# Replanning the engines' order in a fused decoder layer, without filler matmuls between its units

## The chip, the cores and the metric

One Trainium2 chip, all 8 cores. The batch of 32 sequences is cut into 8 parts of 4, one for each core, and no core talks to another. The metric is the device time of one execution in microseconds, which is that of the slowest core.

## The reference

A layer of three parts, each followed by a residual and a LayerNorm, on `x` (32, 128, 128) with a context `ctx` of the same shape:

```python
x = _layernorm(x + mixer(x))                     # mixer(x) = x + out, see below
x = _layernorm(x + cross_attention(x, ctx, ctx))
x = _layernorm(x + ffn(x))

# mixer: RMS norm, causal depthwise convolution over 4 tokens, silu, one projection to dt, v, gate
dt    = clip(softplus(dt_raw + dt_bias), 0.001, 2);  gate = sigmoid(gate_raw)
v_in  = rope(v) * dt                             # then sums with decay exp(-dt) within chunks of 32,
final = scan_in_chunks(v_in, -dt)                # carried from chunk to chunk
out   = (head_mix(final) * gate) @ out_proj_w
# cross attention: 16 heads of 8, keys and values from ctx
scores = Q @ K.T / sqrt(8)                       # only the 32 largest of the 128 in each row stay
context = softmax(top_32(scores)) @ V;  out = context @ Wo + bo
# ffn: 128 -> 512 -> 128, inputs, weights and hidden values rounded to 8 bits
```

## The kernel before

Each core has 4 sequences of 128 tokens, tokens or channels on the 128 partitions. The mixer runs in three groups of sequences (`MIXER_GROUPS`: 0, then 1, then 2 and 3), the output part (attention's output, LayerNorm, feed-forward) in three other groups (0 and 1, then 2, then 3). Between them lies the attention in 32 units, one for two heads of one sequence (8 units a sequence).

A unit goes through all engines. TensorE makes its scores (`scores`), ScalarE copies them to SBUF (`scores_copy`, one of 8 slots). VectorE finds the 32 largest of each row in four rounds (`top.4u` to `top.4u+3`): MAX8 takes eight values, MATCH_REPLACE8 removes them, for both heads. Then GpSimd subtracts the 32nd value (`gaps`) and the largest (`falls`), TensorE turns the first (`turn_gaps`), ScalarE takes signs (`signs`), TensorE counts ties (`rank`), ScalarE makes the bar (`barred`), TensorE sums up the exponent (`weigh`, `bar_rest`), ScalarE takes the exponential (`exps`), and TensorE multiplies with the values (`times_v`). For unit 0 the scores come by a shortcut straight from the mixer's gated product (`wqc`, `kw`, `mk`, `raw_start`, `first_raw`, put together by VectorE in `first_scores`), so that its search needn't wait for the first LayerNorm and projection. The last unit's weights are made on VectorE (`probs.31`).

What sets the order: each engine executes its instructions in the order in which they are written, and waits on semaphores for the others. That order is one hand-kept list, ORDER, of names `step.n`. Every engine's program walks through the same list and takes out its own steps, so the place of a step matters only against the other steps of the same engine. Names that matter below: on TensorE `xs_turn` (turns the normalised input), `x_turn`, `ctx_turn`, `project_kv`, `project_dt`, `conv.1` (the convolution of group 1; that of group 0 is on VectorE); on ScalarE `wqc_copy`, `conv_exp`, `k_copy_low`, `dt_exp`, `oT_copy`, `sum_of_top`; on GpSimd `setup_marks`, `conv_cap`, `clip_xn`.

TensorE has three kinds of filler, matmuls whose result nobody reads or that add zeros: `warm.n` (WARM[n] of them, ahead of the first unit and, from 10 on, at the end), `idle.n` (IDLE[n], into unused columns of a PSUM bank) and `pad.n` (PAD[n], zeros added to a sum). All are 128x256 in bf16.

```python
WARM = (8, 1, 2, 2, 3, 6, 7, 5, 3, 2, 3, 18, 3, 9,)
IDLE = (9, 12, 5, 2, 6, 1, 3, 4, 1, 3, 3, 2, 5,)
PAD = (9, 4, 2, 2, 2, 6,)
```

Of the kernel before, what the change touches and what calls it, by code (L numbers as in the profile page):

```python
# [95 lines left out]
def head_masks():  # L96
# [23 lines left out]
    top.2 scores.1 conv.2 top.3 scores_copy.1 conv_sigmoid.1 top.4 gaps.0 conv_exp.2 silu.1 top.5 project_dt.1  # L120
    falls.0 scores.2 top.6 conv_cap.2 project_values.1 dt_exp.1 scores_copy.2 weigh.0 top.7 v_copy.1 dt_cap.1
    scores.3 k_copy_low.1 top.8 gaps.1 turn_gaps.0 project_gate.1 softplus.1 v_attn_copy.0 falls.1 top.9 signs.0
    rope.1 gate_exp.1 top.10 k_copy_high.1 pad.0 mixer_residual.1 rank.0 v_attn_copy.1 cum.1 scores_copy.3 vin.1
    barred.0 pad.1 scores.4 top.11 conv_sigmoid.2 cap_cum.1 bar_rest.0 top.12 ctx_turn.2 decay.1 exps.0
    scores_copy.4 silu.2 weigh.1 top.13 decays.1 ctxT_copy.2 turn_gaps.1 gate_cap.1 times_v.0 chunk_cum.1 state.1
    signs.1 chunk_decay.1 project_kv.2 top.14 chunk_exps.1 k_copy_low.2 seed.1 scores.5 carry.1 carry_cum.1
    project_dt.2 top.15 rank.1 top.16 barred.1 gaps.2 gate_sigmoid.1 top.17 idle.0 turn_gaps.2 falls.2 scores_copy.5
    bar_rest.1 signs.2 mix.1 top.18 scores.6 gaps.3 exps.1 falls.3 top.19 mx_copy.1 scores_copy.6 weigh.2 top.20
    barred.2 gated.1 rank.2 gaps.4 scores.7 top.21 project_out.1 residual.0 dt_exp.2 turn_gaps.3 mixer_sum.1
    bar_rest.2 top.22 exps.2 mixer_mean.1 dt_cap.2 mixer_spread.1 top.23 mixer_rstd.1 top.24 falls.4 signs.3  # L130
    mixer_offset.1 quantise_w1.0 top.25 x1.1 scores_copy.7 idle.1 x1_turn.1 weigh.3 top.26 x1T_copy.1 barred.3
    rank.3 project_q.1 top.27 q_copy.1 top.28 bar_rest.3 turn_gaps.4 scores.8 signs.4 top.29 project_values.2 exps.3
    top.30 scores_copy.8 weigh.4 softplus.2 scores_copy.9 rank.4 top.31 scores.9 top.32 times_v.1 times_v.2
    v_attn_copy.2 gaps.5 top.33 barred.4 times_v.3 v_copy.2 falls.5 bar_rest.4 scores.10 top.34 exps.4 turn_gaps.5
    signs.5 gaps.6 weigh.5 top.35 gaps.7 rank.5 top.36 scores_copy.10 barred.5 falls.6 scores.11 top.37
    scores_copy.11 rope.2 k_copy_high.2 idle.2 scores.12 top.38 bar_rest.5 turn_gaps.6 exps.5 project_vT.0 top.39
    scores_copy.12 project_gate.2 top.40 signs.6 weigh.6 falls.7 gate_exp.2 rank.6 gaps.8 cum.2 barred.6 scores.13
    vT_copy.0 top.41 idle.3 turn_gaps.7 cap_cum.2 bar_rest.6 times_v.4 top.42 gaps.9 exps.6 signs.7 decay.2 idle.4
    weigh.7 chunk_cum.2 top.43 rank.7 top.44 vin.2 decays.2 times_v.5 barred.7 mixer_residual.2 chunk_decay.2
    state.2 scores_copy.13 turn_gaps.8 falls.8 chunk_exps.2 exps.7 bar_rest.7 scores.14 top.45 seed.2 times_v.6  # L140
    gate_cap.2 signs.8 weigh.8 carry_cum.2 top.46 barred.8 carry.2 rank.8 fold.0 top.47 gate_sigmoid.2 turn_gaps.9
    top.48 falls.9 bar_rest.8 mix.2 exps.8 gaps.10 signs.9 top.49 weigh.9 gaps.11 rank.9 mx_copy.2 top.50
    scores_copy.14 times_v.7 barred.9 gated.2 exps.9 pad.2 bar_rest.9 top.51 turn_gaps.10 falls.10 project_out.2
    top.52 signs.10 falls.11 weigh.10 top.53 mixer_sum.2 rank.10 scores.15 barred.10 mixer_mean.2 top.54 gaps.12
    mixer_spread.2 pad.3 turn_gaps.11 bar_rest.10 ctx_copy.0 top.55 falls.12 mixer_rstd.2 top.56 exps.10 gaps.13
    signs.11 weigh.11 top.57 mixer_offset.2 rank.11 quantise_w2.0 x1.2 times_v.8 top.58 barred.11 idle.5 x1_turn.2
    scores_copy.15 bar_rest.11 turn_gaps.12 x1T_copy.2 top.59 exps.11 project_q.2 top.60 signs.12 weigh.12 q_copy.2
    top.61 rank.12 scores.16 times_v.9 top.62 times_v.10 barred.12 scores_copy.16 top.63 turn_gaps.13 inverse.0
    scores.17 top.64 signs.13 bar_rest.12 times_v.11 scores_copy.17 rank.13 top.65 falls.13 exps.12 scores.18
    barred.13 weigh.13 scores_copy.18 gaps.14 top.66 exps.13 bar_rest.13 falls.14 turn_gaps.14 top.67 scores.19  # L150
    top.68 signs.14 gaps.15 weigh.14 rank.14 barred.14 residual.1 top.69 times_v.12 falls.15 times_v.13
    scores_copy.19 top.70 gaps.16 bar_rest.14 exps.14 turn_gaps.15 scores.20 falls.16 signs.15 weigh.15 top.71
    top.72 gaps.17 rank.15 scores_copy.20 barred.15 times_v.14 scores.21 normalise.0 top.73 fold_copy.0 bar_rest.15
    turn_gaps.16 exps.15 falls.17 top.74 signs.16 idle.6 weigh.16 quantise_bias.0 rank.16 scores_copy.21 top.75
    barred.16 times_v.15 top.76 ctx_copy.1 pad.4 bar_rest.16 turn_gaps.17 inverse.1 top.77 turn_weights.0 exps.16
    normalise.1 signs.17 weigh.17 gaps.18 top.78 copy_weights.0 rank.17 falls.18 scores.22 top.79 attn_residual.0
    barred.17 top.80 gaps.19 on_turn.0 scores_copy.22 bar_rest.17 exps.17 turn_gaps.18 top.81 falls.19 signs.18
    weigh.18 gaps.20 top.82 rank.18 oT_copy.0 scores.23 barred.18 top.83 exps.18 bar_rest.18 turn_gaps.19 top.84
    attn_out.0 signs.19 weigh.19 falls.20 top.85 rank.19 barred.19 top.86 attn_sum.0 pad.5 bar_rest.19 turn_gaps.20
    times_v.16 scores_copy.23 top.87 attn_mean.0 signs.20 top.88 times_v.17 scores.24 exps.19 attn_spread.0 top.89  # L160
    weigh.20 rank.20 attn_rstd.0 times_v.18 top.90 scores_copy.24 attn_offset.0 barred.20 gaps.21 x2.0 top.91 idle.7
    bar_rest.20 idle.8 turn_gaps.21 top.92 falls.21 exps.20 scores.25 signs.21 clip_x2.0 times_v.19 top.93 weigh.21
    gaps.22 x2_round.0 rank.21 top.94 hidden_bias.0 scores_copy.25 falls.22 barred.21 xq_turn.0 exps.21 top.95
    bar_rest.21 gaps.23 turn_gaps.22 top.96 scores.26 signs.22 weigh.22 falls.23 top.97 rank.22 scores_copy.26
    barred.22 scores.27 gaps.24 top.98 xqT_copy.0 turn_gaps.23 scores_copy.27 bar_rest.22 ffn_residual.0 signs.23
    top.99 hidden.0 top.100 exps.22 scores.28 h_round.0 weigh.23 falls.24 top.101 rank.23 clip_hidden.0 times_v.20
    scores_copy.28 top.102 barred.23 scores.29 exps.23 bar_rest.23 turn_gaps.24 top.103 top.104 signs.24 idle.9
    weigh.24 rank.24 scores_copy.29 top.105 barred.24 times_v.21 times_v.22 relu.0 top.106 times_v.23 gaps.25
    bar_rest.24 turn_gaps.25 top.107 residual.2 ctx_copy.2 top.108 inverse.2 scores.30 signs.25 attn_residual.2
# [1764 lines left out]
```

How the kernel before makes its waits and increments, by code:

```python
    def wait(self, n=None):  # L199
        self.eng.wait_ge(self.sem, self.n if n is None else n)
# [32 lines left out]
def wait(eng, sem, value):  # L233
    if value > 0:
        eng.wait_ge(sem, value)
# [207 lines left out]
        @block.sync  # L444
# [6 lines left out]
            sp.dma_start(win_sb[:, :], in_proj_w[:, :]).then_inc(q["in_w_loaded"], 16)  # L451
            sp.dma_start(cst[:, :], late[:, :]).then_inc(q["late_loaded"], 16)
            sp.dma_start(wts[:, W_EARLY:], weights[:, W_EARLY:]).then_inc(q["w_loaded"], 16)
            sp.dma_start(x_sb[:, others, :], x_v[:, others, :]).then_inc(q["x_loaded"], 16)
            sp.dma_start(ctx_sb[:, others, :], ctx_v[:, others, :]).then_inc(q["ctx_loaded"], 16)
            sp.dma_start(w1_sb[:, :, :], w1.rearrange("(c p) d -> p c d", c=FC)).then_inc(q["ffn_w_loaded"], 16)
            sp.dma_start(w2_sb[:, :], w2[:, :]).then_inc(q["ffn_w_loaded"], 16)
            sp.dma_start(bias_sb[:, :], ffn_bias[:, :]).then_inc(q["ffn_w_loaded"], 16)
            for f, which in enumerate(OUTPUT_GROUPS):
                w = part(which)
                sp.wait_ge(*o[f].at("out_ready"))
                sp.dma_start(out_v[:, w, :], out_sb[:, w, :]).then_inc(q["out_stored"], 16)
            sp.wait_ge(q["out_stored"], 16 * len(OUTPUT_GROUPS))
# [7 lines left out]
            def xs(self, g):  # L471
                w = part(MIXER_GROUPS[g])
                self.e.wait_ge(*m[g].at("rms_ready"))
                self.e.tensor_tensor(
                    xs[:, w, :], x_sb[:, w, :],
# [951 lines left out]
            def copy_weights(_):  # L1427
                a.wait_ge(q["ffn_wT"], 1)
```

## Time and profile before

| | us |
|---|---|
| runs | 136.22, 137.2, 137.2, median 137.2 |
| profiled execution, span of its slowest core (core 5) | 135.6 |
| spans of its other cores | 134.0 to 135.6 |
| VectorE busy on core 5 | 117.2 |
| TensorE busy on core 5 | 119.6 |
| ScalarE, GpSimd busy on core 5 | 110.3, 87.9 |

The profile was taken of one execution, apart from the timed runs; its span runs from the first to the last instruction of a core. A matmul's duration includes its way through the array, so that consecutive ones overlap: eight in a row are shorter than eight times one. Times in a timeline are counted from the span's start.

### The profile page before, as it was taken

To read this page: it belongs to the slowest core of one execution; us is meant where nothing else is said; L and a number is where in the kernel's file an instruction comes from. 1 tells how busy PE (TensorE), PEld (TensorE's weight loads), DVE (VectorE), ACT (ScalarE), POOL (GpSimd) and SP (SyncE) were. 2 spreads that over 40 slices of the span, in tenths; PEclk is the share of its full clock that TensorE was granted. 3 is DMA by queue.
4 is the path that set the end of the run, shared out by engine and by line. 5 is a ranking of instruction groups with operands and counts; after the bars stand their busy time and mean duration, and the time that the engine had idled before them with its cause. 6 is when DMAs were issued, how large, how long until landed. Compare 5 with 4: busy or idle time off the path is not lost.

```text
span 135.6 us, 3339 instructions; the slowest of 8 cores (134.0 to 135.6 us)
## 1 busy us (share of the span) xinstructions
PE 119.6 (88%) x847; PEld 93.2 (69%) x847; DVE 117.2 (86%) x696; ACT 110.3 (81%) x361; POOL 87.9 (65%) x180
## 2 busy tenths in 40 slices
...
DMA packets 3069, 2.46 MB, mean 18 GB/s; under 512 B 229, under 2 KB 2794, under 8 KB 3050
## 3 DMA queue, kind: packets, MB, share of 16 engines
...
q8 instruction: 7, 0.11, 0.3%
...
## 4 chain that ended last, share of the span: by engine, by line
PE 40%; ACT 24%; POOL 15%; DVE 9%; issue 9%; ACTq 0%; POOLq 0%
PE ps_probsT L1464 12%; PE ps_rank L1464 6%; PE ps_scores L1464 6%; PE ps_ctx L1464 5%; DVE top L843 4%; DVE rest L863 3%; ACT qT L1047 3%; PE ps_rank L1702 3%; ACT barredT L1313 3%; PE ps_e L1464 3%; PE ps_d L1464 3%; ACT prT L1330 2%; POOL fall L784 2%; ACT signT L1304 2%; POOL convdiag L656 2%
## 5 line engine op out<-in xcount | busy, mean ns | idle before, releaser
L843 DVE MAX8 top<-rest 128x8 f32<-128x128 f32 x192 | 45.9, 282 | 0.0
L863 DVE MATCH_REPLACE8 rest<-top,rest 128x128 f32<-128x128 f32 x130 | 35.0, 278 | 0.0
L784 POOL TENSOR_TENSOR fall<-sc_sb,top 128x256 f32<-128x256 f32 x31 | 19.5, 631 | 8.6 <-PE ps_probsT L1464 7.2
L774 POOL TENSOR_TENSOR gap<-sc_sb,top 128x256 f32<-128x256 f32 x31 | 19.1, 616 | 5.2 <-DVE top L843 2.7
L1464 PE MATMUL ps_scores<-kmaskT,qT 128*128 128x256 f32 x62 | 20.1, 407 | 0.1
L1464 PE MATMUL ps_probsT<-ident_sb,fall 128*128 128x128 f32 x124 | 19.5, 281 | 0.0
L1313 ACT ACTIVATE barredT<-ps_rank,cst 128x256 bf16<-128x256 f32 x31 | 14.7, 474 | 3.9 <-PE ps_rank L1464 3.0
L1464 PEld LDWEIGHTS ps_probsT<-ident_sb,fall 128*128 128x128 f32 x124 | 16.9, 198 | 0.9 <-issue 0.5
L863 DVE MATCH_REPLACE8 rest<-top,sc_sb 128x128 f32<-128x128 f32 x64 | 17.2, 277 | 0.0
L1464 PEld LDWEIGHTS ps_ctx<-vaug,prT 128*128 128x128 f32 x120 | 15.4, 191 | 0.6 <-ACT prT L1330 0.2
L843 DVE MAX8 top<-sc_sb 128x8 f32<-128x128 f32 x64 | 15.1, 278 | 0.7 <-ACT sc_sb L1047 0.7
L1464 PE MATMUL ps_ctx<-vaug,prT 128*128 128x9 f32 x120 | 15.0, 244 | 0.0
L1464 PE MATMUL ps_probsT<-half,zeros 128*128 128x256 bf16 x56 | 12.4, 276 | 2.9 <-ACT prT L1330 2.1
L1330 ACT ACTIVATE prT<-ps_probsT 128x256 f32<-128x256 f32 x31 | 11.8, 380 | 3.7 <-PE ps_probsT L1464 3.5
L1306 ACT ACTIVATE nonzeroT<-signT 128x256 bf16<-128x256 bf16 x31 | 12.9, 417 | 1.0
L1702 PE MATMUL ps_rank<-ident_sb,gap 128*128 128x128 f32 x62 | 12.5, 284 | 1.3 <-ACT barredT L1313 1.2
L1047 ACT ACTIVATE sc_sb<-ps_scores 128x256 f32<-128x256 f32 x31 | 11.7, 377 | 1.6 <-PE ps_scores L1464 1.6
L1304 ACT ACTIVATE signT<-ps_rank 128x256 bf16<-128x256 f32 x31 | 11.9, 384 | 0.7 <-PE ps_rank L1702 0.7
L1464 PEld LDWEIGHTS ps_probsT<-half,zeros 128*128 128x128 bf16 x56 | 5.8, 105 | 7.4 <-issue 4.0
L1464 PEld LDWEIGHTS ps_scores<-kmaskT,qT 128*128 128x128 f32 x62 | 9.6, 195 | 1.4 <-issue 1.0
L863 DVE MATCH_VALUE_LOAD rest<-top,rest 128x8 f32 x130 | 10.3, 79 | 0.0
L1702 PEld LDWEIGHTS ps_rank<-ident_sb,gap 128*128 128x128 f32 x62 | 7.2, 145 | 3.8 <-issue 2.8
...
## 6 DMA issues: line engine op xcount, KB each, us to landing
...
```

The costliest lines, as they stand in the source:

```text
L656: st.done(g_.tensor_scalar(convdiag[:, j, :], ident, convw[:, j:j + 1], None, ALU.mult))
L774: g_.tensor_tensor(gap[:, u % MARKS, :, :], sc_sb[:, s, :, :], top[:, s, :, TOPK - 1:TOPK].broadcast_to([P, HG, S]), ALU.subtract)\
L784: g_.tensor_tensor(fall[:, u % MARKS, :, :], sc_sb[:, s, :, :], top[:, s, :, 0:1].broadcast_to([P, HG, S]), ALU.subtract)\
L843: ins = v.max(top[:, s, j, 8 * r:8 * r + 8], left(j))
L863: ins = v.match_replace(rest[:, u % RESTS, j, :], top[:, s, j, 8 * r:8 * r + 8], left(j), TAKEN)
L1047: return a.activation(out_, in_, ACT.Identity, bias=bias, scale=scale)
L1304: a.activation(signT[:, n, :], ps_rank[:, GAP_AT], ACT.Sign).then_inc(q["signs_made"], 1)
L1306: a.activation(nonzeroT[:, n, :], signT[:, n, :], ACT.Square).then_inc(q["nonzero_made"], 1)
L1313: a.activation(barredT[:, u % MARKS, :], ps_rank[:, RANK_AT], ACT.Relu, bias=rank_from)\
L1330: ins = a.activation(out_, in_, ACT.Exp, scale=SCALE)
L1464: return t.matmul(out_, lhsT, rhs, start=start, stop=stop)
L1702: ins = t.transpose(ps_rank[:, token(j)], gap[:, u % MARKS, j, :], ident)
```

## The change

ORDER is replaced by another list. It holds the same steps, without the 13 `idle` and the 6 `pad` steps (803 names instead of 822). The functions, the constants and the 14 `warm` steps stay. The head and the end of the diff, with the places spoken of below:

```diff
-    xs.0 setup_idents.0 squares.0 rms.0 setup.0 warm.0 x_turn.0 warm.1 xs_turn.0 xn.0 conv.0 warm.2 ctx_turn.0
-    warm.3 wqc.0 warm.4 project_kv.0 conv_exp.0 ctxT_copy.0 conv_cap.0 xT_copy.0 setup_keys.0 conv_sigmoid.0 warm.5
-    project_dt.0 setup_marks.0 k_copy_low.0 silu.0 dt_exp.0 project_values.0 bias.0 wqc_copy.0 dt_cap.0 rope.0 kw.0
...
-    squares.2 mix.0 gated.0 xs_turn.1 warm.8 project_out.0 rms.2 xn.1 first_raw.0 k_copy_high.0 clip_xn.1
-    mixer_sum.0 first_scores.0 warm.9 conv.1 mixer_rstd.0 ctxT_copy.1 mixer_offset.0 xs.2 x1.0 top.0 conv_exp.1
...
-    ctx_copy.3 top.126 hidden_bias.1 inverse.3 on_turn.2 signs.30 normalise.3 top.127 last_exps.31 rank.30 weigh.30
-    oT_copy.2 probs.31 xqT_copy.1 attn_out.2 barred.30 bar_rest.30 sum_of_top.31 ffn_residual.1 hidden.1 exps.30
-    times_v.30 h_round.1 probs_turn.31 probs_turn.32 exps.31 clip_hidden.1 exps.32 warm.10 times_v.31 times_v.32
-    hidden_bias.2 warm.11 xq_turn.2 attn_sum.2 attn_rstd.2 relu.1 x2.2 clip_x2.2 ffn_out.1 xqT_copy.2 out_sum.1
-    warm.12 hidden.2 ffn_residual.2 out_mean.1 clip_hidden.2 out_spread.1 out_rstd.1 out_offset.1 warm.13 ffn_out.2
-    out.1 out_sum.2 out_rstd.2 out.2
+    squares.0 setup.0 rms.0 xs.0 xs_turn.0 warm.0 xn.0 conv.0 ctx_turn.0 warm.1 warm.2 warm.3
+    ctxT_copy.0 wqc.0 warm.4 wqc_copy.0 warm.5 conv_exp.0 setup_keys.0 conv_cap.0 project_kv.0 conv_sigmoid.0
+    x_turn.0 warm.6 setup_mix.0 k_copy_low.0 silu.0 project_dt.0 project_values.0 dt_exp.0 project_gate.0 kw.0
...
+    gate_sigmoid.0 mix.0 xn.1 squares.2 gated.0 clip_xn.1 project_out.0 ctxT_copy.1 conv.1 mk_copy.0 mixer_sum.0
+    rms.2 mixer_rstd.0 raw_start.0 first_raw.0 conv_exp.1 mixer_offset.0 xs.2 x1.0 first_scores.0 x1_turn.0
+    residual.0 top.0 xs_turn.2 x1T_copy.0 xn.2 project_q.0 project_v.0 top.1 clip_xn.2 q_copy.0 falls.0 scores.1
+    top.2 conv.2 conv_cap.1 scores_copy.1 top.3 conv_sigmoid.1 top.4 project_kv.1 gaps.0 conv_exp.2 scores.2 silu.1
+    top.5 conv_cap.2 project_dt.1 scores_copy.2 k_copy_low.1 scores.3 top.6 falls.1 project_values.1 dt_exp.1
+    weigh.0 top.7 dt_cap.1 v_copy.1 setup_marks.0 top.8 scores_copy.3 project_gate.1 k_copy_high.1 scores.4
+    turn_gaps.0 top.9 v_attn_copy.0 softplus.1 signs.0 gaps.1 cum.1 scores_copy.4 top.10 cap_cum.1 gate_exp.1
+    conv_sigmoid.2 scores.5 rope.1 rank.0 top.11 barred.0 top.12 scores_copy.5 turn_gaps.1 v_attn_copy.1 silu.2
+    ctx_turn.2 top.16 signs.1 scores.6 gaps.2 project_dt.2 top.17 bar_rest.0 rank.1 decay.1 exps.0 vin.1 ctxT_copy.2
+    chunk_cum.1 weigh.1 top.13 falls.2 scores_copy.6 decays.1 scores.7 chunk_decay.1 state.1 gate_cap.1 chunk_exps.1
+    top.14 barred.1 seed.1 scores_copy.7 turn_gaps.2 gate_sigmoid.1 bar_rest.1 times_v.0 carry_cum.1 top.15 carry.1
...
+    rank.29 falls.29 x2_round.1 times_v.27 falls.30 exps.28 top.123 barred.29 hidden_bias.1 weigh.29 top.124
+    sum_of_top.30 gaps.30 bar_rest.29 xq_turn.1 neg_max.31 turn_gaps.30 top.125 times_v.28 exps.29 xqT_copy.1
+    times_v.29 signs.30 top.126 hidden.1 rank.30 ctx_copy.3 last_exps.31 weigh.30 top.127 inverse.3 bar_rest.30
+    barred.30 normalise.3 probs.31 sum_of_top.31 on_turn.2 oT_copy.2 exps.30 attn_out.2 h_round.1 probs_turn.31
+    probs_turn.32 times_v.30 exps.31 clip_hidden.1 exps.32 times_v.31 times_v.32 ffn_residual.1 attn_sum.2
+    attn_rstd.2 relu.1 x2.2 clip_x2.2 ffn_out.1 xq_turn.2 warm.10 hidden_bias.2 xqT_copy.2 out_sum.1 hidden.2
+    ffn_residual.2 out_mean.1 clip_hidden.2 out_spread.1 out_rstd.1 out_offset.1 ffn_out.2 out.1 warm.11 out_sum.2
+    out_rstd.2 out.2 warm.12 warm.13
```

## Rows read from the trace of the kernel before

**Rows 1.** The cores: span, mean granted clock of TensorE.

```profile
core 0: 134.2 us, clock 1.000
...
core 4: 134.7 us, clock 0.995
core 5: 135.6 us, clock 0.985
```

**Rows 2.** The page's first part, core 5: busy us, share of the span, instructions.

```profile
PE 119.6 (88%) x847; PEld 93.2 (69%) x847; DVE 117.2 (86%) x696; ACT 110.3 (81%) x361; POOL 87.9 (65%) x180
```

**Rows 3.** Timeline of VectorE, core 5: start, us, instruction, idle before it.

```profile
16.91 0.61 DVE L923 SCALAR_TENSOR_TENSOR sc_sb<-ps_scores,rs,bias_scores 128x128 f32<-128x128 f32 x2 [0.62 <-ACT rs L1080]
...
21.10 0.49 DVE L843 MAX8 top<-sc_sb 128x8 f32<-128x128 f32 x2 [0.46 <-ACT sc_sb L1047]
```

**Rows 4.** Waits of VectorE, core 5, 17 to 122 us: total, times, longest.

```profile
DVE carr L930 <- POOL seeds L566: 0.7, 1, 0.7
DVE top L843 <- ACT sc_sb L1047: 0.7, 2, 0.5
```

**Rows 5.** Timeline of VectorE, core 0, after its last search.

```profile
122.03 0.48 DVE L998 SCALAR_TENSOR_TENSOR masked<-rest,ex 128x128 f32<-128x128 f32 x2
123.37 0.17 DVE L1001 RECIPROCAL last_rden<-sums 128x2 f32<-128x2 f32 x1 [0.85 <-ACT top_exps L1291]
```

**Rows 6.** Timeline of VectorE, core 5, at the same place.

```profile
123.35 0.49 DVE L998 SCALAR_TENSOR_TENSOR masked<-rest,ex 128x128 f32<-128x128 f32 x2 [1.43 <-ACT ex L1319]
```

**Rows 7.** Timeline of TensorE, core 5, 0 to 17 us.

```profile
1.05 1.89 PE L1464 MATMUL ps_d<-half 128*128 128x256 bf16 x8 [1.05 <-POOL half L605]
...
5.14 0.42 PE L1498 MATMUL ps_rank<-ident_sb,xs 128*128 128x128 f32 x1
...
6.49 0.79 PE L1464 MATMUL ps_scores<-center,wts 128*128 128x128 f32 x2
...
8.08 0.73 PE L1464 MATMUL ps_ctx<-ctxT,wts 128*128 128x128 f32 x2 [0.16 <-ACT ctxT L1047]
8.64 0.82 PE L1464 MATMUL ps_d<-half 128*128 128x256 bf16 x6
9.30 0.41 PE L1464 MATMUL ps_rank<-xc,win_sb 128*128 128x128 f32 x2
...
11.69 0.93 PE L1464 MATMUL ps_d<-half 128*128 128x256 bf16 x7
...
15.26 0.49 PE L1464 MATMUL ps_b<-wts,y 128*128 128x128 f32 x2
15.58 0.60 PE L1464 MATMUL ps_scores<-mk,y 128*128 128x256 f32 x2
...
16.29 1.13 PE L1464 MATMUL ps_d<-xnp,convdiag 128*128 128x128 f32 x8
```

**Rows 8.** Timeline of VectorE, core 5, near the start.

```profile
4.23 0.35 DVE L874 SCALAR_TENSOR_TENSOR xs<-x_sb,rms,vec 128x128 f32<-128x128 f32 x1 [1.18 <-ACT rms L1080]
```

**Rows 9.** Timeline of ScalarE, core 5, near the start.

```profile
7.55 0.31 ACT L1113 ACTIVATE ze<-z 128x128 f32<-128x128 f32 x1 [3.35 <-DVE z L892]
...
10.11 0.28 ACT L1047 ACTIVATE wqcT<-ps_scores 128x128 f32<-128x128 f32 x1
```

**Rows 10.** Stretches of core 5: us, busy time of each engine, PEclk, DMA share, GB/s.

```profile
24.00:40.00 16.00, 13.68 (x101) 10.91 (x100) 15.32 (x98) 14.05 (x49) 13.36 (x28) 1.00 0.00 1
...
72.00:76.00 4.00, 3.92 (x21) 3.14 (x20) 4.00 (x27) 2.62 (x8) 2.20 (x5) 0.68 0.00 0
...
96.00:104.00 8.00, 8.00 (x55) 5.61 (x54) 8.00 (x52) 6.74 (x19) 5.19 (x8) 1.00 0.00 1
108.00:116.00 8.00, 6.67 (x55) 5.36 (x55) 8.00 (x53) 7.80 (x31) 5.88 (x13) 1.00 0.01 2
```

**Rows 11.** Timeline of TensorE, core 4, near the start.

```profile
9.94 0.59 PE L1464 MATMUL ps_rank<-xc,win_sb 128*128 128x128 f32 x2
```

**Rows 12.** Timeline of TensorE, core 5, in the tail.

```profile
127.24 2.14 PE L1464 MATMUL ps_rank<-half 128*128 128x256 bf16 x18
```

More of the change, by code:

```diff
@@ L120 @@
[L120 to L169, printed above, removed]
@@ L180 @@
[L180 to L184 removed]
+    setup_idents.0 squares.0 setup.0 rms.0 xs.0 xs_turn.0 warm.0 xn.0 conv.0 ctx_turn.0 warm.1 warm.2 warm.3
@@ new lines @@
+    ctxT_copy.0 wqc.0 warm.4 wqc_copy.0 warm.5 conv_exp.0 setup_keys.0 conv_cap.0 project_kv.0 conv_sigmoid.0
+    x_turn.0 warm.6 setup_mix.0 k_copy_low.0 silu.0 project_dt.0 project_values.0 dt_exp.0 project_gate.0 kw.0
+    dt_cap.0 rope.0 softplus.0 xT_copy.0 cum.0 gate_exp.0 rope_sum.0 kw_copy.0 squares.1 cap_cum.0 mk.0 vin.0
+    decay.0 rms.1 ctx_turn.1 mixer_residual.0 gate_cap.0 bias.0 chunk_cum.0 decays.0 chunk_decay.0 setup_wo.0 warm.7
+    state.0 chunk_exps.0 bias_copy.0 warm.8 seed.0 xs.1 k_copy_high.0 carry_cum.0 warm.9 carry.0 xs_turn.1
@@ new lines @@
+    top.14 barred.1 seed.1 scores_copy.7 turn_gaps.2 gate_sigmoid.1 bar_rest.1 times_v.0 carry_cum.1 top.15 carry.1
+    project_kv.2 signs.2 top.18 falls.3 exps.1 mix.1 rank.2 top.19 mixer_residual.1 mx_copy.1 top.20 k_copy_low.2
+    gated.1 gaps.3 project_out.1 top.21 barred.2 mixer_sum.1 turn_gaps.3 dt_exp.2 weigh.2 mixer_mean.1 top.22
+    mixer_spread.1 bar_rest.2 mixer_rstd.1 top.23 falls.4 signs.3 top.24 mixer_offset.1 gaps.4 x1.1 top.28 gaps.5
+    x1_turn.1 rank.3 times_v.1 dt_cap.2 x1T_copy.1 exps.2 top.29 quantise_w1.0 project_q.1 barred.3 q_copy.1
@@ new lines @@
+    turn_gaps.4 weigh.3 top.25 scores.8 top.30 scores_copy.8 signs.4 scores.9 top.26 rank.4 scores_copy.9 top.27
+    softplus.2 scores.10 barred.4 top.31 bar_rest.3 project_values.2 top.32 exps.3 falls.5 v_attn_copy.2 turn_gaps.5
+    weigh.4 scores_copy.10 cum.2 gaps.6 signs.5 bar_rest.4 scores.11 top.33 rank.5 k_copy_high.2 cap_cum.2 top.34
+    v_copy.2 decay.2 barred.5 gaps.7 top.35 exps.4 chunk_cum.2 turn_gaps.6 scores_copy.11 project_vT.0 weigh.5
+    top.36 signs.6 chunk_decay.2 bar_rest.5 scores.12 falls.6 vT_copy.0 times_v.2 top.40 rope.2 times_v.3
```

52 lines of the change are left out of this document (39 added, 13 removed).

## The prediction, made before the changed kernel ran

> **What bounds the kernel now.** I began with the cores, to see what the reported time is made of. The program ends with its slowest core, 135.6 us, while an undisturbed core needs 134.2 to 134.7 [rows 1]. The busy shares name no single engine: TensorE and VectorE both stand near 87% [rows 2]. So I read VectorE in order of time. It starts the second unit's search at 21.10 [rows 3] and on the same core would have been through with the last unit at 121.92, which is 123.35 less the 1.43 it then waited [rows 6]: 100.8 us for 31 units, 3.25 us each, with the mixers' scans among them. Its waits in that time are one of 0.7 for the carry of the second mixer group and two of 0.7 in all for scores, of which 0.46 lie just before 21.10 [rows 3, 4]. So between its first and last search it idles some 0.9 us in 101: the search sets the pace, and TensorE, ScalarE and GpSimd only have to keep up. The time is then three parts: the way to the second search (21.1), the search (100.8), and the tail from the last search to the end, which on core 0 is 134.2 - 122.0 = 12.2 us [rows 1, 5].
>
> One thing breaks this. On core 5 TensorE's granted clock is 0.68 over 72 to 76 us (part of it at 1.2 GHz, the rest at 2.4) [rows 10]. VectorE did not notice, but TensorE and ScalarE came out behind, and the tail started with the 1.43 us of waiting [rows 6]. That is the difference between 135.6 and the 134.7 of core 4, which started later.
>
> **The change, part by part.** *Fillers out.* 13 `idle` and 6 `pad` steps go, 56 and 25 matmuls by IDLE and PAD. At full clock one takes 0.11 us (seven in 0.93, the last 0.27 long) [rows 7], so 8.9 us of TensorE's 119.6. The direct gain is nothing: VectorE is busy 8.00 of 8.00 us at 96 to 104 [rows 10], and a free TensorE doesn't shorten a search. The indirect gain is that TensorE can catch up after a slow stretch: it removes the 0.9 us by which core 5 exceeds core 4 (bounds 0.9 gained, or 0.5 lost if a slow stretch falls so late that nothing can be made up). I take the gain, since the slow stretch seen ended 45 us before the end.
>
> *Start.* Here I follow the new list, engine by engine, with the old durations on core 5.
> 1. `xs.0` ends at 4.58 [rows 8]. Its transpose ran at 5.14, behind `x_turn` and a filler [rows 7]; now it is first, at 4.63. The convolution, for whose end ScalarE waited until 7.55 [rows 9], ends at 7.0. That is 0.5 us gained.
> 2. But TensorE now does nothing before 4.63, and then, before `wqc`, eight fillers, the context's transpose and five more. At that hour a filler takes 0.21 (eight in 1.89) [rows 7], because the matmuls run at half speed until about 8.7: 4.84 + 8 x 0.21 + 0.21 + 5 x 0.21 = 7.8, and `wqc` (0.79 long, before at 6.49) ends at 8.6 instead of 7.3.
> 3. On ScalarE `wqc_copy.0` (0.28) now stands in front of `conv_exp.0`, which waits behind it though its input is there at 7.0. It starts at 8.9; before, it started at 7.55 [rows 9]. That is 1.3 us lost on the chain that sets the start.
> 4. The sigmoid's product then arrives about 10.5. TensorE still has 9 fillers, `project_kv.0`, `x_turn.0` and 7 fillers ahead of `project_dt.0`. With the clock up at 8.7 the nine last from 8.4 to 9.5, the two products (0.33 each, an estimate: just over half of the 0.56 from 8.08 to the next matmul at 8.64) to 10.1, and seven at 0.11 to 10.9; before it was 9.30 [rows 7]: 1.6 us late. Core 4, whose clock came up later, has 9.94 there [rows 11], and would have 11.7: 1.8 late.
> 5. From there to the gated product the list keeps the chain of VectorE; ScalarE had put a key copy in front of `dt_exp.0` and no longer has it there, so 1.5 late.
> 6. `conv.1` (eight matmuls, 1.13 long [rows 7]) now stands between `project_out.0` and `raw_start.0`, `first_raw.0`. The output projection, before at 15.26, comes at 16.8, takes TensorE 0.3, the convolution runs to 18.1, the two products (the second 0.60 long) to 19.1 [rows 7]: the first scores at 19.15 instead of 16.91 [rows 3], 2.2 late.
> 7. The second unit's scores hang on `x1.0`, not on these products, so the 0.46 us that VectorE waited before 21.10 closes: the second search starts at 22.9, 1.8 late; on a core like 4, 2.0 late. I take 2.0, because the slowest core counts. Bounds: if the fillers ran at 0.11 from the beginning, steps 2 to 4 cost nothing and 0.25 is left; if the clock came up only after `warm.6` began, near 11.5, it is 2.5.
>
> A half-speed start is also what the Trainium skill, TensorE: Matmul & The Clock Gate, section "What's actually happening", describes: the lower clock is the default and activity releases it. By that rule a TensorE that starts at 4.6 rather than 1.05 stays slow longer, which leads to the upper bound, 2.5; the rows of before, which all start at 1.05, can't show it.
>
> *Search.* The rounds are interleaved in places (`top.16` and `top.17` before `top.13`); each round's instructions are the same and `rest` has a buffer for each of two units, so that costs nothing as long as scores come early, and `scores.2` to `scores.7` come earlier than before. On GpSimd `falls.0` now stands before `conv_cap.1`, and `setup_marks.0` (four instructions, taken out of the start, where nothing waited for them) before `gaps.1` and `cap_cum.1`. Behind it the second mixer group waits: cum, decay, state, seed, carry. Worked through with the old durations, VectorE waits about 0.2 for `cum.1`, 0.3 for `state.1` and 0.4 for `carry_cum.1`, 0.9 us as before. TensorE's part of that chain loses 34 fillers between 24 and 40 us, and if its clock drops there, its few projections take twice as long; I add 0.3. Bounds: 0.9 gained (no wait at all) and 1.1 lost (each of the waits doubled).
>
> *Tail.* VectorE waits 0.85 for the sums of the last unit [rows 5], because ScalarE has `oT_copy.2` and others ahead; now `oT_copy.2` comes behind, worth 0.4. Nine fillers in front of the last `ffn_out.2` and eighteen in front of `xq_turn.2` move behind it, worth 0.3 together, as TensorE was through with them about when the data came. Against this, TensorE now has five matmuls or so in the 2.3 us between its last weighted sum and `xq_turn.2`, where 18 fillers ran [rows 12]. If the clock drops, the transpose, three fillers, bias, `hidden.2` and `ffn_out.2` take about 1.0 more. So between 0.7 gained and 0.3 lost. I take 0.3 lost, since that stretch is far emptier than the one before the drop at 72 us.
>
> No DMA is moved: SyncE's queue holds only loads and the three stores, which wait for `out_ready`.
>
> *Sum.* 134.7 (core 4, no lag) + 2.0 + 0.3 + 0.3 = 137.3 us of span, against 135.6 now. The runs' median, 137.2, stands 1.6 above that span; so **138.9 us**, 1.2% slower.
>
> **Rivals.**
> *The clock falls among the units.* At 1.2 GHz TensorE does one unit's matmuls more slowly than VectorE searches one: in the slow stretch it was busy for 3.92 of 4.00 us [rows 10] and came out 1.4 late. If two or three such stretches come and scores are late in one, 1.4 to 2.8 are added: 140.3 to 141.7. For it: of 13.7 us of matmuls at 24 to 40 us [rows 10], 3.7 were fillers (34 by 0.11). Against it: at 96 to 104 and 108 to 116, where the list has no filler, the clock stayed at 1.00 [rows 10], and a late TensorE is a full one. 17%. By the Trainium skill, TensorE: Matmul & The Clock Gate, section "Why this matters for your kernels", pauses between bursts of matmuls cost the clock; the trace agrees at 72 us, while at 108 to 116, with 1.3 of 8 us without a matmul, the clock held.
>
> *It gets faster.* One mechanism: the matmuls are at full speed from the start. Then `wqc_copy.0` is through at 7.25, `conv_exp.0` waits for nothing, the second search is late by 0.25 only, and with core 5's lag gone and 0.7 off the tail the sum is 134.7 + 0.3 - 0.7 = 134.3, or 135.9. It decides where the fillers before `wqc` take under 0.12 us each; in the rows they take 0.21. 12%.
>
> *The gains eat the loss.* Clock up near 7, so the second search 1.2 late; a tail 0.7 shorter with the clock kept; the waits of the search as before: 135.2 of span, 136.8. 23%.
>
> **How the numbers follow.** My forecast, the late start with the search unharmed, has 48% and by itself reaches from 137.8 to 140.0. A measurement of this kernel tells 1% from no change, that is 135.8 and 138.6. Of my forecast's 48 some 36 lie above 138.6, with the clock's 17 slower 53%; its other 12 and the 23 of the third rival make 35% within 1%; faster 12%. The range 136.5 to 141.0 leaves out most of the faster case and the worst of the clock's.
>
> **What would show it.** Right: `conv_exp.0` starts near 8.9, `project_dt.0` near 11, the first scores at 19 and the second search near 23; VectorE idles about 1 us from there to its last round; the tail is 12 to 13 us. Wrong: a first exp near 7.5, a second search near 21, or VectorE waiting several us for scores, with the clock at half in that stretch.

## The result and the profile after

The changed kernel takes 146.05 us (median of 4 runs, 145.8 to 147.05) against 137.2: the ratio is 1.0646, 95% interval 1.0605 to 1.0687. It is 6.5% slower where 1.2% was forecast, and the range ended at 141.0. The profiled execution has a span of 144.1 us, 1.95 below that median (1.6 before). Ratios leave out executions that are slow throughout, as single ones of several kernels are; of the new order with all fillers, below, that leaves one time (146.36), of the new order with the old start two (144.44 and 145.58).

Cores of the kernel after, one line each: span, mean granted clock of TensorE.

```profile
core 0: 142.0 us, clock 0.952
core 5: 144.1 us, clock 0.929
core 6: 143.0 us, clock 0.952
```

The page of the kernel after, busy time and share of the span; then the granted clock in 40 slices of 3.6 us.

```profile
PE 117.1 (81%) x766; PEld 92.4 (64%) x766; DVE 117.3 (81%) x696; ACT 110.5 (77%) x361; POOL 87.6 (61%) x180
PEclk9999999999985799999659999956999999999999
```

Against [rows 1, 2], VectorE's work is the same (117.3 us, before 117.2); the 8.5 us are idle time. The clock line has three holes, at slices 12 to 14, 20 to 21 and 27 to 28. VectorE on core 5, in order of time: its first scores, the second search, its last round, its last instruction.

```profile
18.71 0.61 DVE L922 SCALAR_TENSOR_TENSOR sc_sb<-ps_scores,rs,bias_scores 128x128 f32<-128x128 f32 x2 [1.43 <-PE ps_scores L1463]
...
22.35 0.47 DVE L842 MAX8 top<-sc_sb 128x8 f32<-128x128 f32 x2
...
100.49 0.49 DVE L842 MAX8 top<-sc_sb 128x8 f32<-128x128 f32 x2 [3.06 <-ACT sc_sb L1046]
...
131.00 0.26 DVE L862 MATCH_REPLACE8 rest<-top,rest 128x128 f32<-128x128 f32 x1
132.22 0.49 DVE L997 SCALAR_TENSOR_TENSOR masked<-rest,ex 128x128 f32<-128x128 f32 x2 [0.95 <-ACT ex L1318]
...
141.72 0.41 DVE L965 TENSOR_SCALAR out_sb<-ps_d,mv,rs 128x128 f32<-128x128 f32 x1 [0.60 <-ACT rs L1079]
```

Cut at the first scores and at the end of the last round, core 5 reads:

| core 5, us | before | after | difference |
|---|---|---|---|
| to the first scores | 16.91 | 18.71 | +1.8 |
| first scores to end of last round | 105.0 (to 121.92) | 112.55 (to 131.26) | +7.5 |
| from there to the end | 13.7 | 12.8 | -0.9 |
| span | 135.6 | 144.1 | +8.5 |

So the loss is in the search, the stretch to which the prediction gave 0.3 us more. VectorE's waits there on core 5, 22 to 131 us (time in total, number, longest):

```profile
DVE top L842 <- ACT sc_sb L1046: 5.1, 2, 3.1
DVE fin L929 <- ACT shrink L1155: 2.1, 2, 1.8
DVE cum L929 <- ACT dt_ L1140: 0.7, 1, 0.7
DVE cdr L929 <- POOL cc L538: 0.6, 1, 0.6
```

8.5 us, where before only the carry (0.7) and a last bit of the scores stood [rows 4]. They fall at 47 to 58 us (3.1, third mixer group), at 77.4 (2.04, scores of unit 16) and at 100.5 (3.06, scores of unit 23); the other 0.3 is at 33 us. Now TensorE ahead of them. First its rows at three places, each the first row after a wait:

```profile
40.81 0.33 PE L1616 MATMUL ps_c<-ident_sb,x 128*128 128x128 f32 x1 [1.53 <-ACT x L1046]
...
70.11 0.69 PE L1616 MATMUL ps_b<-ident_sb,x 128*128 128x128 f32 x2 [1.91 <-ACT x L1046]
...
93.16 0.69 PE L1786 MATMUL ps_d<-ident_sb,on 128*128 128x128 f32 x2 [0.95 <-POOL on L790]
```

Then busy time of each engine in stretches of 4 us, with the granted clock as the fourth column from the end:

```profile
36.00:40.00 4.00, 2.47 (x19) 1.80 (x17) 4.00 (x26) 3.47 (x14) 1.98 (x6) 1.00 0.00 0
40.00:44.00 4.00, 2.98 (x17) 2.74 (x18) 4.00 (x28) 3.08 (x9) 3.75 (x7) 0.75 0.01 2
44.00:48.00 4.00, 3.39 (x8) 1.55 (x8) 3.31 (x18) 2.13 (x6) 2.48 (x2) 0.50 0.00 0
...
68.00:72.00 4.00, 2.09 (x9) 1.40 (x8) 4.00 (x27) 2.98 (x11) 3.67 (x5) 0.66 0.00 0
72.00:76.00 4.00, 4.00 (x19) 3.76 (x18) 3.29 (x21) 2.81 (x9) 3.83 (x5) 0.50 0.01 4
...
92.00:96.00 4.00, 3.05 (x14) 2.33 (x13) 4.00 (x27) 2.35 (x8) 2.74 (x5) 0.65 0.00 2
96.00:100.00 4.00, 4.00 (x17) 3.38 (x18) 1.43 (x9) 2.41 (x10) 0.84 (x3) 0.50 0.00 0
```

Each wait is that of a transpose (`x1_turn.1`, `x1_turn.2`, `on_turn.0`) for a normalised value. Around each the clock of core 5 goes from 1.00 to 0.50, which is 1.2 GHz, and TensorE, busy 4.00 of 4.00 us at 72 and 96, falls behind; a few us later VectorE waits for scores (busy 1.43 of 4.00 us at 96).

A wait alone does not decide it. Cores 6 and 7 make the same first wait and keep their clock; their third mixer group then waits 0.42 and 0.54 us, where core 5 has 3.1. Core 6:

```profile
42.20 0.33 PE L1616 MATMUL ps_c<-ident_sb,x 128*128 128x128 f32 x1 [1.53 <-ACT x L1046]
```

```profile
44.00:48.00 4.00, 3.27 (x18) 2.18 (x17) 4.00 (x26) 3.46 (x11) 3.83 (x4) 1.00 0.00 0
```

On core 5 itself, waits of 1.19 us at 28.6 and 1.52 at 52.6 left the clock at 1.00. What decides, no run here shows.

In the kernel before, the same stretch of core 5 had 12 fillers in front of `x1_turn.1`, which still waited 1.15 us, while the clock stayed at 1.00:

```profile
36.86 1.47 PE L1464 MATMUL ps_ctx<-half 128*128 128x256 bf16 x12
39.48 0.33 PE L1617 MATMUL ps_c<-ident_sb,x 128*128 128x128 f32 x1 [1.15 <-ACT x L1047]
```

```profile
40.00:44.00 4.00, 3.12 (x20) 2.09 (x19) 4.00 (x27) 3.37 (x11) 3.83 (x5) 1.00 0.01 4
```

At the other two places the old list has one filler and none, and the transposes `x1_turn.2` and `on_turn.0` don't wait:

```profile
67.08 0.44 PE L1617 MATMUL ps_b<-ident_sb,x 128*128 128x128 f32 x2
...
86.02 0.38 PE L1787 MATMUL ps_d<-ident_sb,on 128*128 128x128 f32 x2
```

So the first of the three waits has lost its fillers; the other two were made by the new order.

### The profile page after: what moved, and what is told of

Its sections match the earlier page's. It is cut to its first block, busy times and chain, and to the rows that moved or that the text cites. A ratio compares the mean times of both kernels' runs of the same rounds, so it can differ in the third digit from the quotient of the medians.

```text
span 144.1 us, 3178 instructions; the slowest of 8 cores (142.0 to 144.1 us)
## 1 busy us (share of the span) xinstructions
PE 117.0 (81%) x766; PEld 92.3 (64%) x766; DVE 117.4 (81%) x696; ACT 110.4 (77%) x361; POOL 87.5 (61%) x180
## 4 chain that ended last, share of the span: by engine, by line
PE 51%; ACT 27%; issue 11%; POOL 7%; DMA 2%; DVE 2%; ACTq 0%; POOLq 0%
PE ps_probsT L1463 10%; PE ps_scores L1463 9%; PE ps_ctx L1463 6%; PE ps_rank L1463 6%; PE ps_d L1463 5%; PE ps_rank L1701 4%; PE ps_e L1463 4%; ACT signT L1303 3%; ACT barredT L1312 3%; ACT nonzeroT L1305 2%; PE ps_b L1463 2%; DMA x_sb<-in_x 2%; ACT junk L1064 2%; ACT sc_sb L1046 2%; ACT x L1046 2%
## 5 line engine op out<-in xcount | busy, mean ns | idle before, releaser
L842 DVE MAX8 top<-rest 128x8 f32<-128x128 f32 x192 | 45.1, 279 | 0.0
L783 POOL TENSOR_TENSOR fall<-sc_sb,top 128x256 f32<-128x256 f32 x31 | 18.9, 615 | 12.1 <-PE ps_probsT L1463 12.0
L1463 PE MATMUL ps_scores<-kmaskT,qT 128*128 128x256 f32 x62 | 22.5, 448 | 3.1 <-ACT sc_sb L1046 2.6
L1463 PE MATMUL ps_probsT<-ident_sb,fall 128*128 128x128 f32 x124 | 20.2, 289 | 0.0
L1463 PEld LDWEIGHTS ps_probsT<-ident_sb,fall 128*128 128x128 f32 x124 | 17.7, 206 | 1.4 <-issue 0.6
L1701 PE MATMUL ps_rank<-ident_sb,gap 128*128 128x128 f32 x62 | 13.1, 295 | 5.8 <-ACT barredT L1312 5.4
L1463 PEld LDWEIGHTS ps_ctx<-vaug,prT 128*128 128x128 f32 x120 | 16.1, 196 | 0.9 <-issue 0.4
L1463 PEld LDWEIGHTS ps_scores<-kmaskT,qT 128*128 128x128 f32 x62 | 10.7, 216 | 5.4 <-ACT sc_sb L1046 3.1
L1463 PE MATMUL ps_probsT<-half,zeros 128*128 128x256 bf16 x31 | 9.0, 289 | 2.1 <-ACT prT L1329 2.0
L1463 PE MATMUL ps_rank<-nonzeroT,by_nonzero 128*128 128x256 bf16 x31 | 9.2, 296 | 1.2 <-ACT nonzeroT L1305 1.0
```

The costliest lines, as they stand in the source:

```text
L783: g_.tensor_tensor(fall[:, u % MARKS, :, :], sc_sb[:, s, :, :], top[:, s, :, 0:1].broadcast_to([P, HG, S]), ALU.subtract)\
L842: ins = v.max(top[:, s, j, 8 * r:8 * r + 8], left(j))
L1463: return t.matmul(out_, lhsT, rhs, start=start, stop=stop)
L1701: ins = t.transpose(ps_rank[:, token(j)], gap[:, u % MARKS, j, :], ident)
```

## The experiments

In the expectations of the first four runs, theory 1 is the clock: without the fillers it falls behind these waits, and the scores come late. Theory 2 is the new order, which makes them late by itself. In the later ones theory A is theory 1, and theory B the part of the order that seemed the likeliest by then, the search rounds that the new list pulls ahead. Diffs of one engine's steps are in that engine's order.

**The 2 by 2.** One kernel has the new order with all 19 filler steps, the `idle` ones behind the TensorE steps that they followed before and the `pad` ones inside the sums that they belong to (shown for two). Another has the old order without the 19.

```diff
 rank.1
+idle.0
 weigh.1
...
 bar_rest.2
+idle.1
 x1_turn.1
...
```

> The new order of every engine, with the 81 filler matmuls (13 idle steps, 6 pad steps) put back on TensorE behind the steps that they followed in the old order. Theory 1 (the clock: without the fillers TensorE falls to half speed in four stretches and its scores and mixer steps come late): granted clock 0.98 or more on every core, VectorE's waits between the start of the second search and the last top step back from 8.5 us to about 1.5 us, time 138 to 139.5 us, which leaves only the start's 1.3 us against the kernel before. Theory 2 (the order: the new order itself brings the scores and the mixer's sums late): the clock comes back, the waits stay near 8 us, time 144.5 to 147 us. A mixture would lie between, and each wait says to which part it belongs.

> The old order of every engine, with the same 19 filler steps left out and nothing else. Theory 1 (the clock): the clock falls among the units as in the changed kernel, VectorE waits for scores that ScalarE copies late, time 141 to 146 us. Theory 2 (the order): fillers are work that nothing waits for, so leaving them out changes the time by less than 1% (136 to 138.5 us), even where some cores' clock falls, as it did in the kernel before at 72 to 76 us without any wait.

New order with fillers: 146.36 us (the other executions 148.43 to 149.46). Most of the clock is back (0.988 on six cores), the time isn't. VectorE's waits, core 0, 22 to 130 us:

```profile
DVE fin L929 <- ACT shrink L1155: 2.2, 2, 1.7
DVE top L842 <- ACT sc_sb L1046: 2.0, 2, 1.8
DVE masked L997 <- ACT ex L1318: 2.0, 1, 2.0
```

These are 6.2 us; on the same core the changed kernel has 7.0, but only in part the same ones. Behind its 12 fillers `x1_turn.1` waits 0.22 us at full clock, and the third mixer group 0.56 us instead of 1.60. At `on_turn.0`, where no filler came, TensorE still waits 0.95 us, the clock falls, and unit 23 waits 1.83 us for its scores:

```profile
92.00:96.00 4.00, 3.85 (x24) 3.36 (x22) 2.93 (x20) 2.52 (x11) 1.37 (x3) 0.73 0.00 0
```

New are 1.7 us in the second mixer group (`fin`, without fillers 0.27), in whose stretch 13 `pad` matmuls now stand, the likely cause, and 2.0 for the last exps (0.95). Fillers copied from one order into another miss the other's waits and are work in the way elsewhere; the time of this run couldn't tell the theories apart. Old order without fillers: 140.47 us, 1.0235 (1.0157 to 1.0312). So the old list's fillers were worth some 3 us, against theory 2, by which nothing waits for them. On core 1 the loss stands at the end:

```profile
120.00:124.00 4.00, 3.54 (x19) 2.73 (x19) 3.18 (x21) 3.87 (x18) 1.36 (x3) 0.66 0.01 2
124.00:128.00 4.00, 4.00 (x31) 3.15 (x30) 1.13 (x5) 1.49 (x6) 1.49 (x1) 0.92 0.00 0
```

The clock falls at 120 us, and VectorE then waits 2.7 us for the last attention output, 1.6 before. On the two slowest cores (138.7) this wait is 3.9 (core 0) and 2.7 (core 6); core 6, whose clock also falls at 28 to 36 us, waits 3.7 us for scores (core 5 before 0.7).

**Three fillers only.** Instead of all 81 matmuls, 35 at the three waits.

```diff
+IDLE = (12, 15,)
+PAD = (8,)
...
 bar_rest.2
+idle.0
 x1_turn.1
...
 bar_rest.10
+idle.1
 x1_turn.2
...
 turn_gaps.18
+pad.0
 on_turn.0
```

> The changed kernel with three fillers put in, and only these: 12 matmuls ahead of the transpose of the second group's x1 (where TensorE waits 1.53 us at 40.8 us of core 5), 15 ahead of that of the third (1.91 us at 70.1) and 8 ahead of the first transpose of the attention's output (0.95 us at 93.2). After each of these waits the granted clock falls to 0.50. Theory A (the clock that falls behind these waits makes the scores late): clock above 0.97 on nearly all cores, VectorE's idle time among the rounds falls from 5 to 8.5 us to 2 to 4 us, time 140 to 142.5 us. Theory B (the rounds that are pulled ahead): the waits before rounds 64 and 92 stay above 0.9 and 2.5 us even at full clock, time 144 us or more.

141.59 us, 1.0319 (1.0297 to 1.0341): 4.5 us of the 8.85 are back. VectorE's waits on core 0, 22 to 124 us, are one line, and the clock stays at 1.00 in the stretches where it fell:

```profile
DVE fin L929 <- ACT shrink L1155: 0.7, 2, 0.4
```

```profile
44.00:48.00 4.00, 3.27 (x18) 2.36 (x18) 4.00 (x23) 3.37 (x11) 3.83 (x4) 1.00 0.02 4
72.00:76.00 4.00, 3.60 (x29) 3.00 (x27) 3.94 (x26) 3.37 (x9) 3.35 (x7) 1.00 0.00 0
96.00:100.00 4.00, 3.33 (x27) 2.62 (x25) 4.00 (x27) 3.26 (x10) 2.26 (x5) 1.00 0.00 0
```

That is theory A, for the three places together: as long as TensorE runs at 2.4 GHz, the new list's order of rounds, scores and mixer steps does not lengthen the search, which on core 0 takes 104.9 us from first scores to last round, before 105.0.

**The order of the rounds.** The new list takes first rounds of a unit up to three rounds ahead of the last ones of the unit before. One kernel puts them in turn (shown at one place), another brings them into the old order.

```diff
-top.88 top.92 top.89 top.90 top.91
+top.88 top.89 top.90 top.91 top.92
```

> The changed kernel with one thing undone: VectorE takes its 128 search rounds in turn (0, 1, 2 and on), its scans stay where the new list has them, every other engine keeps the new order. In the new list the first rounds of a unit stand up to three rounds (0.9 us each) ahead of the last rounds of the unit before (92 before 89, 90 and 91; 64 before 63). Theory B (the pulled-ahead rounds ask for scores before they are there): the waits of 1.0 to 2.0 us before round 64 and of 3.0 us before round 92 shrink by up to 0.9 and 2.7 us, and the time falls by 2.5 to 4 us, to 142 to 143.5 us. Theory A (the scores come late by themselves, behind TensorE's waits and its half clock): the next round then has to wait as long, VectorE's idle time among the rounds stays within 1 us of the 5 to 8.5 us of the changed kernel, time 145 to 147 us.

> The kernel before with one thing changed: VectorE takes its 128 search rounds in the order of the new list, its scans between them stay at their places, all other engines keep the old order with all fillers. Theory B (pulled-ahead rounds): waits for scores before rounds 64 and 92, 1 to 3 us slower than the kernel before, 138.5 to 140.5 us. Theory A: the old list makes scores some 5 us ahead of their use (those of unit 23 leave TensorE at 88.5 and are asked for at 93.6 us), so three rounds of 0.9 us are covered, and the time is within 0.7% of the kernel before, 136.5 to 138.2 us.

Rounds in turn: 146.29 us, no gain; on core 5 the wait before unit 23 shrank to 0.84, and smaller ones came up before units 22, 30 and 31 (0.31, 0.76, 0.66) and for the last exps (1.61 instead of 0.95). The late scores are late whoever asks. In the old order the new rounds cost 5.0 us (1.0365, 1.0309 to 1.0422). I had expected none: on core 0 waits of 1.98 at 70.6 us and 1.49 at 74.9 stand before units 15 and 16, whose scores the old list makes just in time. A list is matched to itself; half of another one is worse than either.

**The start.** The old order of TensorE ahead of `x1_turn.0` and of ScalarE ahead of `x1T_copy.0`, first without and then with the fillers.

```diff
-xs_turn.0 warm.0 ctx_turn.0 warm.1 warm.2 warm.3 wqc.0
+warm.0 x_turn.0 warm.1 xs_turn.0 warm.2 ctx_turn.0 warm.3 wqc.0
...
-project_out.0 conv.1 raw_start.0 first_raw.0
+raw_start.0 mix.0 xs_turn.1 warm.8 project_out.0 first_raw.0 warm.9 conv.1
 x1_turn.0
```

> The changed kernel (no fillers) with the old order of TensorE's steps ahead of the turn of x1 and of ScalarE's steps ahead of the copy of it; the rest of the new order stays. If the start costs what the traces show (second search at 22.35 instead of 21.10 us on core 5, 22.76 instead of 21.34 on core 0): second search at 21.1 to 21.4 us and the time 1.2 to 1.5 us under the changed kernel, 144.5 to 145 us. Rival: the second search starts earlier but the late scores further on swallow it, and the time stays within 0.5 us of the changed kernel.

> The new order with the 81 fillers put back and with the old start on TensorE and ScalarE: only the new order of the middle and the tail differs from the kernel before. Theory 1 (the clock): within 1% of the kernel before, 136.5 to 138 us. Theory 2 (the order): 143 to 146 us, the clock full.

> The changed kernel with all three undone together: the old start on TensorE and ScalarE, VectorE's rounds in turn, the three fillers. If start, clock and pulled-ahead rounds are the causes, what is left of the change costs less than 2 us: 137 to 139.5 us, VectorE's idle time among the rounds 1.5 to 3 us, first scores at 16.9. If ScalarE's and GpSimd's new order is a cause of its own (its part in state and shrink, 1.6 to 3.4 us in the kernel with the old start and fillers), 141 us or more.

The first scores came at 16.9 to 17.7 us in all three. Without fillers that is 144.44 and 145.58 us (the other executions 147.40 and 147.48; 1.0573, 1.0476 to 1.0669), an interval that overlaps the changed kernel's: whether the start is worth its 1.3 us or is swallowed by a late TensorE, as the rival says, these times leave open. The trace shows what took part of it back. On four cores (0, 1, 2, 7) the clock falls once more, at 28 to 36 us, the second mixer group waits 1.06 to 1.46 us, and the spans are 141.8 to 142.7; on the other four it waits 0.28 and they are 140.1 to 141.4, where the trace of the changed kernel has no core under 142.0.

With all fillers 147.93 (1.0803, 1.072 to 1.0885), where theory 1 had 136.5 to 138: a miss, for the clock was not full. The second mixer group waits 1.7 us on three cores and 3.2 to 3.4 on the five whose clock falls at 28 to 36 us; the slowest core (146.2) is one of the three, and waits 6.0 us for scores behind later falls. With the three fillers and the rounds in turn the start seems to count: 140.21 (1.022, 1.0171 to 1.0269), 1.4 under the kernel with the three fillers; that run also carried the change of the rounds.

**The end.** The new list has 30 `warm` matmuls behind the last product. With the three fillers they look like this on core 0, beside VectorE's last instruction.

```profile
133.16 6.05 PE L1463 MATMUL ps_rank<-half 128*128 128x256 bf16 x30
```

```profile
134.52 0.41 DVE L965 TENSOR_SCALAR out_sb<-ps_d,mv,rs 128x128 f32<-128x128 f32 x1 [0.60 <-ACT rs L1079]
```

They end at 139.2, 4.3 us behind VectorE, and the span ends with them (139.5).

```diff
 ffn_out.2
-warm.11 warm.12 warm.13
```

> The kernel with the three fillers, without the 30 matmuls that the new list has behind the last product of the feed-forward step (warm 11, 12 and 13). In that kernel they ran for 4 to 6 us, most of it at half clock, and ended 2.8 to 4.3 us after VectorE's last instruction, where a store needs 1.9 to 2.0. If they end the program: 1.5 to 2.3 us under the kernel with the three fillers (141.59), 139.3 to 140.1 us, and the span is VectorE's end plus 2.0 us. If they only run beside the last store: within 0.4 us of it.

139.99 us (1.0214, 1.0181 to 1.0247): 1.6 less. Do they cost the changed kernel anything, and do they explain the next run, one filler alone?

> The changed kernel with eight filler matmuls at one place alone: ahead of the first transpose of the attention's output, where TensorE waits 0.95 us at 93.2 us and after which the clock falls to 0.50. Theory A, each wait of VectorE follows from the fall of the clock just ahead of it: the wait of 3.0 us before round 92 goes (under 0.5 us), the waits at 47 to 58 and at 75 to 77 us stay as they are, time 142.8 to 144 us. If the wait before round 92 is a late echo of the two falls before it, it stays above 2 us and the time above 145 us.

> The kernel with the one filler ahead of the attention's output, without the 30 matmuls behind the last product. With the one filler the wait before round 92 fell from 3.0 to 0.2 to 0.5 us and VectorE ended earlier, but the time stayed; the 30 matmuls ran there at half clock on most cores and ended 1.7 to 4.2 us after VectorE. If they took back what the filler gained: 143 to 144.5 us, VectorE's end plus 2.0. If not: 146 to 147 us as with them.

> The changed kernel, only without those 30 matmuls. In its trace they run at full clock and end 1.7 us after VectorE, where the last store takes 1.9 to 2.0: if the trace is typical, within 0.5 us of the changed kernel, 145.5 to 146.5 us. If half clock at the end is common in its other executions: 1 to 2 us under it, 144 to 145 us.

One filler ahead of `on_turn.0`: the clock at 92 to 96 us of core 0 stays up, and the waits for scores fall to 1.4 us in all, of which 0.25 before unit 23 where 3.03 stood.

```profile
92.00:96.00 4.00, 3.85 (x31) 3.23 (x30) 3.75 (x23) 3.69 (x15) 2.80 (x7) 1.00 0.00 0
```

```profile
DVE fin L929 <- ACT shrink L1155: 1.9, 2, 1.6
DVE top L842 <- ACT sc_sb L1046: 1.4, 2, 1.1
DVE cum L929 <- ACT dt_ L1140: 0.3, 1, 0.3
```

The other waits are as they were, so this stall hangs on the fall just ahead of it and is no echo of the two before. For the first fall cores 6 and 7 above say the same; the second was not taken alone. Yet the time is 146.6: a miss. Without the 30 matmuls the same kernel takes 143.86 (1.052, 1.0454 to 1.0586), inside the forecast: at the end, TensorE at half clock had taken the gain back. In the changed kernel itself they run at full clock, and leaving them out brings nothing (147.1; 1.0744, 1.068 to 1.0807).

**Two bids.** The first undoes the costs found in the new order: the start, the three waits and the end as above, and three steps of GpSimd and ScalarE moved (first diff). The second adds seven fillers to the old order (second diff).

```diff
 setup_keys.0
+setup_marks.0
...
-falls.0 conv_cap.1 gaps.0
+conv_cap.1 falls.0 gaps.0
...
-xqT_copy.1 signs.30 ctx_copy.3 last_exps.31
+last_exps.31 xqT_copy.1 signs.30 ctx_copy.3
```

```diff
-IDLE = (9, 12, 5, 2, 6, 1, 3, 4, 1, 3, 3, 2, 5,)
+IDLE = (9, 12, 5, 2, 6, 3, 3, 4, 1, 3, 3, 2, 5, 5,)
...
 times_v.10
+idle.13
 turn_gaps.13
```

> The new order with all its found costs undone: the old start on TensorE and ScalarE, the marks set up in the start again and the first falls behind the second group's cap on GpSimd, the three fillers, no matmul behind the last product, and ScalarE's exps of the last unit ahead of the copy of the second x2. VectorE's rounds keep the new order. If these are the causes: first scores at 16.9 to 17.5 us, 104.9 to 105.3 us of search, a tail of 10.1 to 10.3, and 136 to 138 us in all, the same as before. If something is left that these do not hold (the order of the other steps): 139 us or more.

> The kernel before with seven fillers more: five ahead of the turned gaps of unit 13, where TensorE waits 0.56 us at 71.4 us, and three instead of one ahead of the third group's x1, all shortly before the stretch (72 to 76 us) in which the clock of cores 3 and 5 falls to 0.68 and after which they end 1.4 us late. If fillers there hold the clock: 136.2 to 137 us, no core with a wait of 1.4 us for the exps of the last unit. If that fall has another cause, no change, 136.8 to 137.6 us.

Mended new order: 139.13 us (1.0138, 1.0095 to 1.0182), not the 136 to 138 expected. What is left stands in three places: 1.0 to 1.5 us before the second mixer group on six cores, 0.5 before unit 16, and 1.7 for the last unit's sums, where moving the exps only exchanged one wait for another. The first is the clock again. TensorE waits 1.2 us near 28 us on all eight cores; on those six its clock then falls, on cores 4 and 6 it does not, their mixer group waits 0.27, and their span is 135.2 (the others 136.3 to 137.1). Core 0, then core 4:

```profile
28.00:32.00 4.00, 3.35 (x14) 2.20 (x12) 3.75 (x25) 2.01 (x7) 2.74 (x6) 0.65 0.00 0
```

```profile
28.00:32.00 4.00, 3.00 (x21) 2.05 (x19) 3.87 (x26) 3.21 (x11) 3.70 (x8) 1.00 0.00 0
```

So of the 1.9 us at most some 1.0 (135.2 against the 134.2 of core 0 [rows 1]) can be put down to the order of the other steps; which step, was not taken apart. Old order with seven fillers: 136.63 us, 0.9981 (0.9951 to 1.0011), which is no difference that this measurement can tell. In its trace core 5, which had 135.6 us at 0.985 [rows 1], is level with core 0; a core below 0.99 is found in 2 of its 10 runs, in 8 of 13 of the kernel before. The fillers thus made the fall rarer, and did not end it.

```profile
core 0: 134.2 us, clock 1.000
...
core 5: 134.3 us, clock 1.000
```

No version was shown to beat the kernel before.

## Why the prediction was wrong

Two steps failed, and for one reason. *Fillers out* gave a direct gain of nothing and an indirect one of 0.9, because a free TensorE can catch up. The first half holds as far as the runs show: with 35 fillers in place of 81 the search took as long as before. The second has the wrong sign: around three waits in which TensorE had nothing to do its clock fell, and it did not catch up in time. *Search* gave 0.3 us and measured 7.5 on core 5. It let interleaved rounds cost nothing "as long as scores come early", followed the scores only to unit 7 and did not ask when those of units 16 and 23 come, nor where the new order makes TensorE wait: two of the three waits are its own. 4.5 us of the loss come back with 35 matmuls that fill the three waits.

The rival *the clock falls among the units* had the mechanism and even the form (scores late after a slow stretch), at 17% and 1.4 to 2.8 us; it is 7.5 us on core 5. It was undersized twice: all three stretches that came on that core hurt, where it counted on one, and each cost 2 to 3 us. What I set against it, the full clock at 96 to 104 and 108 to 116 us without fillers in the list [rows 10], was the wrong sample: a stretch that keeps its clock says nothing about the places where a filler is taken away or a new wait comes. The other ground, that a late TensorE is a full one, held and did not help: at 96 to 100 it was full, at 0.50. I should have looked at what stands behind each filler, and at the waits of the new order. Twelve fillers lie directly ahead of a transpose that waits 1.15 us all the same; that place was in the trace of before. The Trainium skill, TensorE: Matmul & The Clock Gate, section "Why this matters for your kernels", warns of pauses between bursts of matmuls, and of longer ones than these; on core 5 the clock fell to 0.50 around waits of 1.53, 1.91 and 0.95 us, and the measurement decides.

*Start* had the right chain and was oversized. TensorE and ScalarE, core 5:

```profile
7.91 0.39 PE L1463 MATMUL ps_scores<-center,wts 128*128 128x128 f32 x2
...
10.33 0.39 PE L1463 MATMUL ps_rank<-xc,win_sb 128*128 128x128 f32 x2
```

```profile
8.33 0.28 ACT L1046 ACTIVATE wqcT<-ps_scores 128x128 f32<-128x128 f32 x1 [0.91 <-PE ps_scores L1463]
8.51 0.30 ACT L1112 ACTIVATE ze<-z 128x128 f32<-128x128 f32 x1
```

`wqc` starts at 7.91 (7.8 said) and is 0.39 long, not 0.79: the clock was up near 8, not at 8.7, though TensorE had started at 4.72 instead of 1.05. From there everything is 0.4 to 0.6 earlier than said: the exp at 8.51 (8.9), `project_dt.0` at 10.33 (10.9), first scores at 18.71 (19.15), second search at 22.35 (22.9). It is 1.25 us late on core 5 against the 1.8 and 2.0 of the forecast. The upper bound, by a clock that rises later from a later start, was not met. Step 5 misread the list: `k_copy_low.0` still stands in front of `dt_exp.0`; it no longer delays it, as `project_dt.0` now ends later than the copy.

*Search*, besides the clock: that interleaved rounds cost nothing while scores come early holds in the kernel with three fillers. The waits named for the second group were 0.3 for `state.1` (0.28 measured), 0.2 and 0.4 for two others (none).

*Tail*: 0.3 lost was forecast against a core without lag, whose tail was 12.2 us [rows 1, 5]; it is 12.8 on core 5, 0.6 lost, and by another way. The clock stayed at 1.00, but the wait for the last unit's sums shrank by 0.1 and not by 0.4, and one of 0.95 for the last exps came in, which the forecast had not. (Core 5's own tail is 0.9 shorter than before, because its lag of 1.43 us is gone.) That 30 fillers behind the last product can set the end was overlooked.
